# Stores in 1 MB pieces with two in flight, and loads of the fourth image tied to the last pieces of the first

### Which function is being tuned?

```python
xl, xr = jnp.split(x, 2, axis=1)
g = jnp.mean(xl, axis=(2, 3)).reshape(N, 1, Ch)
q = jax.nn.sigmoid(_conv1d(g, w_q, b_q))[:, 0, :]
qk = q[:, :, None] * q[:, None, :]
qk = jax.nn.softmax(qk.reshape(N, Ch * Ch), axis=-1).reshape(N, Ch, Ch)
value = xl.transpose(0, 2, 3, 1).reshape(N, H * W, Ch)
att = jnp.einsum('npc,ncd->ndp', value, qk).reshape(N, Ch, H, W)
x1 = xl * att
gl = jnp.mean(xr, axis=(2, 3)).reshape(N, 1, Ch)
al = jax.nn.sigmoid(_conv1d(gl, w_loc, b_loc)).reshape(N, Ch, 1, 1)
x2 = xr * al + xr
return jnp.concatenate([x1, x2], axis=1) + x
```

### What was edited?

The left stores go from two pieces of 2 MB to four of 1 MB for the first three images (the last image had four already). The right stores go from one transfer of 2 MB for each tile to two of 1 MB. `SUM` is 2048 positions. SyncE issues a store only when the store two before it has landed; loads are not counted. The three first loads of the fourth image are issued when seven of the eight pieces of image 0 have landed, and its last load when the eighth has.

```diff
--- before.py
+++ after.py
@@ -57,7 +57,12 @@
 
     def left_pieces(n):
 
-        step = (2 if n == N - 1 else 4) * GC
+        step = 2 * GC
+        return [(lo, lo + step) for lo in range(0, HW, step)]
+
+    def right_pieces(n):
+
+        step = SUM
         return [(lo, lo + step) for lo in range(0, HW, step)]
 
     def load_pieces(n, side):
@@ -114,7 +119,8 @@
         loaded = {(n, side, t): [sem(f"loaded_{n}_{side}_{t}_{i}") for i in range(len(load_pieces(n, side)))]
                   for n, side in HALVES for t in range(T)}
         left_stored = [[sem(f"left_stored_{n}_{i}") for i in range(len(left_pieces(n)))] for n in range(N)]
-        right_stored = [[sem(f"right_stored_{n}_{t}") for t in range(T)] for n in range(N)]
+        right_stored = [[[sem(f"right_stored_{n}_{t}_{i}") for i in range(len(right_pieces(n)))]
+                         for t in range(T)] for n in range(N)]
         diag_zeroed = sem("diag_zeroed")
         diag_ready = sem("diag_ready")
         ones_ready = sem("ones_ready")
@@ -142,21 +148,33 @@
 
         @block.sync
         def _(sp):
-            def load(n, side):
-                for t in range(T):
+            def load(n, side, tiles=range(T)):
+                for t in tiles:
                     tile = FIRST_TILE[side] + t
                     for (lo, hi), done in zip(load_pieces(n, side), loaded[n, side, t]):
                         sp.dma_start(img[:, n % SLOTS, tile, lo:hi], x_t[n, tile, :, lo:hi]).then_inc(done, 16)
 
+            in_flight = []
+
+            def keep_step(n, stored):
+
+                if len(in_flight) >= 2:
+                    sp.wait_ge(in_flight[-2], 16)
+                in_flight.append(stored)
+
             def store_left(n):
                 for (lo, hi), stored in zip(left_pieces(n), left_stored[n]):
                     sp.wait_ge(left_done, n * G + hi // GC)
+                    keep_step(n, stored)
                     sp.dma_start(out_p[n, :, 0:T, lo:hi], img[:, n % SLOTS, 0:T, lo:hi]).then_inc(stored, 16)
 
             def store_right(n):
                 for t in range(T):
                     sp.wait_ge(right_done, n * T + t + 1)
-                    sp.dma_start(out_t[n, T + t], img[:, n % SLOTS, T + t, :]).then_inc(right_stored[n][t], 16)
+                    for (lo, hi), stored in zip(right_pieces(n), right_stored[n][t]):
+                        keep_step(n, stored)
+                        sp.dma_start(out_t[n, T + t, :, lo:hi],
+                                     img[:, n % SLOTS, T + t, lo:hi]).then_inc(stored, 16)
 
 
             for n, side in HALVES[:2 * SLOTS]:
@@ -172,14 +190,16 @@
                 store_left(n)
                 store_right(n)
                 if n + SLOTS < N:
-                    for stored in left_stored[n]:
+
+                    *landed, last = left_stored[n] + sum(right_stored[n], [])
+                    for stored in landed:
                         sp.wait_ge(stored, 16)
                     load(n + SLOTS, "left")
-                    for stored in right_stored[n]:
-                        sp.wait_ge(stored, 16)
-                    load(n + SLOTS, "right")
+                    load(n + SLOTS, "right", range(T - 1))
+                    sp.wait_ge(last, 16)
+                    load(n + SLOTS, "right", range(T - 1, T))
             for n in range(N):
-                for stored in left_stored[n] + right_stored[n]:
+                for stored in left_stored[n] + sum(right_stored[n], []):
                     sp.wait_ge(stored, 16)
 
         @block.gpsimd
```

### Where does the old version spend its time?

How to read it: one execution, slowest core, us unless ns; L and a number is a source line. 1 busy time by engine, 2 the same in 40 slices (tenths; PEclk the granted TensorE clock), 3 DMA queues, 4 the chain that set the end, 5 groups by cost and what they waited for, 6 DMA issues and landing times.

```text
span 203.9 us, 1212 instructions; the slowest of 8 cores (201.6 to 203.9 us)
## 1 busy us (share of the span) xinstructions
PE 131.7 (65%) x354; PEld 65.5 (32%) x354; DVE 72.1 (35%) x82; ACT 72.9 (36%) x89; POOL 4.9 (2%) x11
## 2 busy tenths in 40 slices
PE   1002439999999999999996024999999993000000
PEld 0000434446445446445442004444544541000000
DVE  5920010425234396234392002035278782000000
ACT  0067489852300999500950734300491000000000
POOL 8100000000000000000000000000000000000000
PEclk9999999999999999999999755599999999555555
DMA  5999999999999999999999999999999999999996
GB/s 161 286 280 328 337 334 347 328 337 341 344 334 337 341 321 379 379 366 354 235 238 344 299 325 315 344 399 366 344 357 341 346 371 357 350 341 350 337 355 232
DMA packets 6184, 67.18 MB, mean 329 GB/s; under 512 B 546, under 2 KB 546, under 8 KB 1570
## 3 DMA queue, kind: packets, MB, share of 16 engines
q1 hardware_dynamic: 6176, 67.11, 97.9%
q10 hardware_dynamic: 2, 0.00, 0.0%
HBM read 33.55 MB, written 33.55 MB: 329 GB/s over the span
## 4 chain that ended last, share of the span: by engine, by line
PE 39%; DMA 36%; ACT 4%; DVE 2%; issue 2%; SPq 0%; ACTq 0%; DVEq 0%
PE att L362 34%; DMA img<-x 22%; DMA out<-img 14%; ACT sum_junk L210 3%; PE z_left L336 2%; PE z_left L331 2%; DVE img L284 1%; PE z_left L344 1%; PE z_right L352 1%; ACT prob L222 0%; SPq L149 0%; DVE left_rep L265 0%; DVE prob L277 0%; ACT tanh_q L217 0%; DVE half_q L270 0%
## 5 line engine op out<-in xcount | busy, mean ns | idle before, releaser
L362 PE MATMUL att<-img,prob 128*128 128x512 f32 x256 | 116.3, 612 | 1.0 <-DVE prob L277 1.0
L362 PEld LDWEIGHTS att<-img,prob 128*128 128x128 f32 x256 | 49.4, 197 | 59.3 <-issue 59.3
L210 ACT ACTIVATE sum_junk<-img 128x2048 bf16<-128x2048 f32 x32 | 61.1, 1908 | 17.6 <-DMA img<-x 15.6
L284 DVE SCALAR_TENSOR_TENSOR img<-att,img 128x1024 f32<-128x1024 f32 x32 | 38.9, 1222 | 57.4 <-PE att L362 57.4
L331 PE MATMUL z_left<-band_q,left_rep 128*128 128x256 f32 x16 | 6.8, 540 | 32.5 <-DVE left_rep L265 32.5
L299 DVE TENSOR_SCALAR img<-img,gain 128x4096 f32<-128x4096 f32 x8 | 18.5, 2350 | 0.4
L228 ACT ACTIVATE gain<-z_right,half_bias 128x2 f32<-128x2 f32 x4 | 1.0, 262 | 45.8 <-PE z_right L352 45.8
L331 PEld LDWEIGHTS z_left<-band_q,left_rep 128*128 128x128 f32 x16 | 3.5, 250 | 35.8 <-issue 35.7
L265 DVE TENSOR_SCALAR left_rep<-ones,left_sum 128x128 f32<-128x128 f32 x8 | 2.6, 342 | 26.6 <-ACT sum_junk L210 26.6
L336 PEld LDWEIGHTS z_left<-left_rep,band_q 128*128 128x128 f32 x32 | 6.0, 263 | 0.5
L210 ACT ACTIVATION_READ_ACCUMULATOR sum_junk<-img 128x1 f32 x32 | 6.0, 187 | 0.0
(11 more groups left out here) (18 smaller groups left out, 13.3 us busy)
## 6 DMA issues: line engine op xcount, KB each, us to landing
img<-x SPq DMA_DIRECT2D x16, 2048.0 KB, 30.7
out<-img SPq DMA_DIRECT2D x14, 2048.0 KB, 29.5
out<-img SPq DMA_DIRECT2D x4, 1024.0 KB, 32.1
taps_row<-conv ACTq DMA_DIRECT2D x1, 0.0 KB
```

The costliest lines, as they stand in the source:

```text
L210: nc.scalar.activation(sum_junk[:, :], img[:, n % SLOTS, FIRST_TILE[side] + t, s * SUM:(s + 1) * SUM], ACT.Copy, accum_out=into[:, t, s:s ...
L284: nc.vector.scalar_tensor_tensor(xl, att[:, (n * G + g) % GBUF], 1.0, xl, ALU.add, ALU.mult)\
L362: att_mm = nc.tensor.matmul(att[:, group % GBUF, d, :], prob[:, n % 2, c, d * P:(d + 1) * P], img[:, n % SLOTS, c, g * GC:(g + 1) * GC], s ...
```

### What were the times without the change?

| what | value |
|---|---|
| median of 3 runs | 206.82 us (206.51 to 206.96) |
| profiled execution, time | 205.55 us |
| profiled execution, span of its slowest core | 203.9 us |
| TensorE busy | 131.7 us (65%) |
| VectorE busy | 72.1 us (35%) |
| ScalarE busy | 72.9 us (36%) |
| bytes moved by the core's DMA engines | 67.18 MB, 329 GB/s over the span |
| share of the 16 DMA engines' span taken by the packets of the one data queue | 97.9% |
| 16 loads of 2048 KB, median from issue to landing | 30.7 us |
| 14 stores of 2048 KB / 4 stores of 1024 KB, median from issue to landing | 29.5 / 32.1 us |

### What was expected?

The prediction took the transfers to bound the kernel from end to end: 206.8 us, less 1.6 us for a sharper turn, plus 0.4 us for gaps, gives 205.6 us. The range was 202.0 to 210.0 us.

### Faster or slower?

About level: a run takes 0.34% less time than it did.

The new kernel takes 205.56 us (median of 22 runs, 205.01 to 206.49) where the kernel before takes 206.17 us beside it (22 runs). The ratio is 0.9966, with a 95% interval of 0.9955 to 0.9978: faster by 0.34%, or 206.17 x 0.0034 = 0.70 us. (The two medians lie 0.61 us apart, which is within that interval.)

A forecast was written before the change was run, and what follows sets the result against it.

The forecast's parts named there:

- That the transfers bound the kernel: Whole kernel: DMA engines at nine tenths or more in all slices but first and last; only the transfer rate counts.
- That engines out of step are held together by the limit: At the turn after image 0's stores: slowest engine some 2 us behind the mean; two pieces in flight stop further drift.
- The 1.6 us from a sharper turn: Turn from image 0's stores to the fourth image's loads: at most 3.2 us to win, half taken, 1.6 us.
- The 0.4 us for gaps between the pieces: Refill between store pieces: lag and issue eat most of a piece's 3.0 us; 0.4 us charged for stray gaps.
- The fear that each piece might lose 0.15 us: Next piece reaches the engines too late at some 28 pieces, no sharper turn: 4.2 us more, 211.0 us; slower 0.38.
- That pieces of 1 MB cost nothing by themselves: All stores: 1 MB pieces cost nothing, since the last four left stores have that size and move 340 GB/s.
- The sum: Whole kernel: 206.8 us less 1.6 us at the turn plus 0.4 us for gaps gives 205.6 us.

### Why was the prediction right on the whole, and where it was wrong?

**The main cause: the limit of two stores in flight makes the 16 DMA engines of a core end nearer together.** Each transfer raises its semaphore 16 times, and between the first and the last rise of the last store lie 3.20 us in the kernel before and 1.09 us in the new one (mean of the 8 cores). From the 63rd MB to the last packet the kernel before takes 4.51 us and the new kernel 3.84 us. These 0.67 us are about the size of the gain of 0.70 us; up to the 63rd MB the new kernel is not ahead (195.77 us against 195.51 us, one execution of each).

The limit is shown to be the part that counts. With the limit taken out of the new kernel the time was 207.85 us, against 207.04, 207.46 and 207.37 us for three kernels on the same chip that keep it (on the last image alone, on all but the last, and throughout with the old load order), and 208.31 us for the kernel before. Two kernels that differ in the limit alone, with pieces of 1 MB and the old load order, took 0.9954 of the kernel before with it and 1.0028 without it, on two chips. The limit and nothing else gave 204.87 us where the kernel before took 205.15 us, which is not clear of the noise.

That the limit acts through the end of the transfers shows in all eight kernels: the end took 4.51 to 4.91 us without it and 3.83 to 4.12 us with it, and the last store's first and last rise lay 2.87 to 3.99 us and 1.09 to 1.71 us apart. That the end is the whole of the gain is argued from its size. Between the two kernels that differ in the limit alone it isn't: there the times lie 0.74%, some 1.5 us, apart and the ends 0.9 us, and where the rest lies is open. The records don't name the engine behind a rise or a packet.

The Trainium skill, "DMA: Bandwidth & Descriptors", section "Why a DMA increments its semaphore by 16 and not by 1", says that a DMA runs on up to 16 engines that finish independently. The trace agrees: a transfer's 16 rises come at separate times, and in the kernel before the DMA share fell through 0.79 and 0.29 in the last two microseconds of work.

**That the transfers bound the kernel: right.** The DMA engines are busy throughout before and after (97.9% and 95.8% of the span). TensorE took 147.9 us instead of 131.7 us in the profiled execution of the new kernel, at a lower granted clock, and the time of that execution was 205.65 us, next to the 205.55 us before.

**That engines out of step are held together by the limit: right, but counted in the wrong place.** The prediction read out of the kernel before that the slowest engine was some 2 us behind the mean, and let this count at the turn from the stores of image 0 to the loads of the fourth image. On the slowest core the rises of the last left store of image 0 show 2.3 us between the first and the last, and the last 1.0 us behind their mean. The engines did come nearer together at the turn, but more by the new load order than by the limit. The parts of the first load of the fourth image landed 3.49 us apart before and 1.16 us apart after (mean of the cores), 1.42 us apart with the limit taken out of the new kernel, and 2.31 us apart with the limit kept and the old load order put back. The prediction left out the place where a lag can't be made up for, the end of the program, where every engine that is through early stands idle.

**The 1.6 us from a sharper turn: this is the step that failed.** The stretch from 28 to 40 MB went from 40.77 to 40.08 us, 0.7 us and not 1.6, and nothing was left of that at the 63rd MB: the first 28 MB had taken 0.49 us longer, and those from 40 to 63 MB took 0.46 us longer. The slow slices of 235 and 238 GB/s became 326 and 210. With the old load order put back and the limit kept, the turn was slower by some 0.6 us (40.94 us against 40.26 to 40.40 us on that chip), and yet the kernel kept its gain: 0.9954 of the kernel before. So with the limit in place nothing of the turn is seen in the time, and why not stays open. Without the limit the new load order did help: pieces of 1 MB took 0.9989 of the kernel before with it and 1.0028 with the old one.

**The 0.4 us for gaps between the pieces: about right in size, not settled in cause.** From 40 to 63 MB the new kernel takes 0.46 us more, but the kernel with the new pieces and load order and no limit, on another chip, shows the same 67.8 us. Two pieces in flight did feed the engines: a store landed after 6.0 us, which is 2.10 MB / 6.0 us = 350 GB/s. The fear that each piece might lose 0.15 us did not come true.

**That pieces of 1 MB cost nothing by themselves: not so.** With all stores in pieces of 1 MB and nothing else changed the kernel took 205.82 us, where the kernel before took 205.15 us beside it (1.0028 of it, 1.0004 to 1.0051). The prediction drew this from 340 GB/s at 190 to 195 us; in that window the last store of 2 MB was still landing, until 192.3 us.

**The sum**, 1.2 us faster, came out larger than the measured 0.70 us, and it came out on the right side for another reason than the one given. That 205.6 us meets the measured 205.56 us is luck: the sum started from 206.8 us, the median of three runs, and the kernel before took 206.17 us beside the new one.

**Cores that end closer together: not the reason in the new kernel, as far as is known.** The slowest core was 1.33 us over the mean of the eight in the 22 runs of the new kernel, and 1.32 us in 35 runs of the kernel before on another chip. In one comparison it counts: the new kernel with the old load order took 0.50 us less (means of 12 runs) than the new kernel without the limit, while the mean of the eight cores was the same (204.72 and 204.70 us). There the slowest core was 0.97 us and 1.48 us over the mean. What sets this distance isn't shown.

### What carries over to other kernels?

Where transfers fill the whole time, look at the last few microseconds in windows of 1 us, and at how far apart the 16 rises of the last transfer's semaphore lie. A DMA share that fades over several windows was engines ending apart here, and the kernel with the long queue paid some 0.7 us for it. A limit on the stores in flight near the end took it back, about 0.3% of the time. The pieces were of equal size, and two of them in flight still kept the engines fed (350 GB/s); it was enough to limit the last image alone. Read a lag between engines as a cost at the end of the program first, before counting on it at a turn in the middle.

### What did the runs show of the hardware that was not expected?

Smaller pieces in a free queue cost time: all stores in 1 MB instead of 2 MB, nothing else changed, took 1.0028 of the time (1.0004 to 1.0051), and the end took 4.91 us, against 4.51 us in the kernel before on another chip. A limit of two pieces of 2 MB did not keep the engines together: from 120 to 190 us the parts of a transfer landed 3.96 us apart on the mean, against 1.51 us with two pieces of 1 MB. With two stores in flight, a change from pieces of 2 MB to one of 1 MB left a gap in which the DMA share of the slowest core fell to 0.14. And the slowest core of the new kernel moved 410 and 414 GB/s in its last two full microseconds, where 340 to 360 was usual. The reason isn't shown: counted from each core's own start, the last packets of the other seven cores ended at 200.4 to 202.8 us, so most were still moving data in the first of the two.
